# Probabilities times values: one matmul of 128 queries, or two of 64 queries each

**Profile.** One profiled execution on the slowest core, in us unless ns is written; L12 is line 12 of the kernel. 1 busy time (PEld: TensorE's weight loads), 2 busy tenths in 40 slices (PEclk: granted clock), 3 DMA queues, 4 the chain that ended last, 5 costly groups with the idle time before them and its releaser, 6 DMA issues.

```text
span 719.5 us, 13139 instructions
## 1 busy us (share of the span) xinstructions
PE 666.7 (93%) x4615; PEld 578.9 (80%) x4615; DVE 347.6 (48%) x918; ACT 298.4 (41%) x528; POOL 142.3 (20%) x189
## 2 busy tenths in 40 slices
PE   3787999999999999999997899999985999999997
PEld 2665888888888888888885788988774889899997
DVE  3645666666666666664165822212248824222222
ACT  2372454545454545443333334444311544433331
POOL 9416111111111111130001711112102200112110
PEclk9897999999999999999999899999996899999999
DMA  5140222222222223220000001021000000110010
GB/s 188 38 88 5 46 48 44 47 44 47 44 47 44 47 44 86 60 44 15 1 1 1 1 30 30 29 58 30 30 30 1 0 1 1 30 59 29 29 45 29
DMA packets 24128, 26.86 MB, mean 37 GB/s; under 512 B 5321, under 2 KB 18385, under 8 KB 24050
## 3 DMA queue, kind: packets, MB, share of 16 engines
q0 software_dynamic: 3840, 12.59, 8.5%
q1 hardware_dynamic: 20260, 13.90, 6.5%
HBM read 12.84 MB, written 1.05 MB: 19 GB/s over the span
## 4 chain that ended last, share of the span: by engine, by line
PE 85%; DVE 9%; ACT 2%; issue 1%; POOL 1%; DMA 0%; SPq 0%; DVEq 0%; ACTq 0%; POOLq 0%
PE bank L1190 18%; PE bank L1326 17%; PE bank L1093 7%; PE bank L1095 6%; PE bank L1094 6%; PE bank L1150 6%; PE bank L1171 6%; PE bank L1172 5%; PE bank L1465 4%; PE bank L1174 1%; PE bank L1152 1%; DVE ln L790 1%; DVE stats L779 1%; PE bank L1275 1%; PE bank L1087 1%
## 5 line engine op out<-in xcount | busy, mean ns | idle before, releaser
L1326 PEld LDWEIGHTS bank<-w,arena 128*128 128x128 f32 (+1 forms) x1088 | 136.1, 187 | 18.2 <-DVE arena L970 4.8
L1326 PE MATMUL bank<-w,arena 128*128 128x128 f32 (+1 forms) x1088 | 145.6, 279 | 4.9 <-DVE arena L970 4.1
L666 ACT ACTIVATE arena<-bank 128x512 f32<-128x512 f32 x192 | 92.2, 490 | 128.7 <-PE bank L1174 88.3
L1190 PE MATMUL bank<-arena 128*128 128x96 f32 x1152 | 144.9, 276 | 0.4 <-ACT arena L666 0.4
L1190 PEld LDWEIGHTS bank<-arena 128*128 128x128 f32 x1152 | 140.6, 193 | 4.2 <-issue 0.5
L829 DVE TENSOR_REDUCE max_part<-bank 128x1 f32<-128x512 f32 (+3 forms) x128 | 73.6, 588 | 33.8 <-PE bank L1150 18.6
L715 ACT ACTIVATE arena<-bank,b 128x512 f32<-128x512 f32 (+2 forms) x96 | 51.6, 545 | 72.9 <-PE bank L1095 72.8
L1150 PE MATMUL bank<-arena_r 128*128 128x512 f32 (+1 forms) x192 | 77.0, 412 | 3.7 <-DVE max_part L829 3.0
L1171 PE MATMUL bank<-arena_r 128*128 128x512 f32 x192 | 78.4, 408 | 1.8 <-DVE arena_r L841 1.4
L970 DVE SCALAR_TENSOR_TENSOR arena<-bank,wsel_f,arena 128x128 f32<-128x128 f32 (+1 forms) x72 | 25.0, 349 | 89.0 <-PE bank L1326 88.6
L1172 PE MATMUL bank<-arena_r 128*128 128x512 f32 x192 | 67.1, 350 | 0.0
(11 more groups left out here) (202 smaller groups left out, 1116.5 us busy)
## 6 DMA issues: line engine op xcount, KB each, us to landing
arena_r<-k_high_up POOLq DMA_DIRECT2D x32, 256.0 KB, 4.0
arena_r<-arena_r POOLq DMA_DIRECT2D x16, 256.0 KB, 2.9
w<-in_w_f SPq DMA_DIRECT2D x16, 256.0 KB, 2.8
w<-in_w_g SPq DMA_DIRECT2D x16, 256.0 KB, 2.8
inverse<-in_inverse SPq DMA_DIRECT2D x1, 896.0 KB
fwd_pair<-in_fwd_pair SPq DMA_DIRECT2D x1, 768.0 KB
w_head<-in_w_qk SPq DMA_DIRECT2D x8, 64.0 KB, 1.7
hidden<-h SPq DMA_DIRECT2D x1, 512.0 KB, 3.2
```

The costliest lines, as they stand in the source:

```text
L666: act.activation(p_t[:, s_first[c]:s_first[c] + width], st[c % 2][:, before:before + width], ACT.Exp, scale=DK ** -0.5).then_inc(probs_rea ...
L1190: mm = pe.matmul(pv[half][:, VW * (j % 4):VW * (j % 4 + 1)], p_t[:, at:at + P], v_head[b][:, i, :], start=(i == 0), stop=(i == j))
L1326: mm = pe.matmul(bank[2 + k % RING[layer]][0:rows, 0:D], hid[:, c, P * t:P * t + rows], w2[i][:, c, :], start=(c == 0), stop=(c == FC - 1))
```

**Old kernel.**

| what | before |
|---|---|
| median of 3 executions | 719.4 us (717.87 to 720.41) |
| span of the profiled execution | 719.5 us |
| TensorE matmul busy | 666.7 us (93%) |
| TensorE weight load busy | 578.9 us (80%) |
| VectorE busy | 347.6 us (48%) |
| ScalarE busy | 298.4 us (41%) |
| line 1190 on the chain that ended last | 18% of the span |
| all of TensorE on that chain | 85% of the span |
| granted TensorE clock, most slices of the span | 0.9 or more of full speed |

**Computes.**

```
q, k, v = jnp.split(qkv, 3, axis=-1)                  # 2 batches, 1024 tokens, 8 heads, 64 channels
attn = jnp.einsum('bihd,bjhd->bijh', q, k) * scale
attn = attn * mask - NEG * (1.0 - mask)               # causal
attn = jax.nn.softmax(attn, axis=2)
res = jnp.einsum('bijh,bjhd->bihd', attn, v)
```

**Change tried.** Each product of `weigh` is split by its 128 queries. Two matmuls of 64 weight columns write PSUM partitions 0 to 63 and 64 to 127. Both move the same values, 66 columns instead of 96: 64 channels, the ones and one column of zeros. VectorE reads the same 65 columns as before.

```diff
                 for i in range(j + 1):
                     c = chunk_of[half, i]
                     at = s_first[c] + P * j - s_chunks[c][2]
-                    mm = pe.matmul(pv[half][:, VW * (j % 4):VW * (j % 4 + 1)], p_t[:, at:at + P], v_head[b][:, i, :], start=(i == 0), stop=(i == j))
+                    for part_at in range(0, P, 64):
+                        mm = pe.matmul(pv[half][part_at:part_at + 64, VW * (j % 4):VW * (j % 4) + DK + 2], p_t[:, at + part_at:at + part_at + 64], v_head[b][:, i, 0:DK + 2], start=(i == 0), stop=(i == j))
                 if j % 4 == 3:
                     mm.then_inc(pv_done[half], 1)
```

**After the run.** Slower: a run takes 2.1% more time than it did.

| what | before | after |
|---|---|---|
| median of 4 executions | 719.9 us | 735.3 us (732.12 to 738.05) |
| ratio after to before, 95% interval | | 1.0207 (1.0179 to 1.0235) |
| span of the profiled execution | 719.5 us | 729.5 us |
| TensorE matmul busy | 666.7 us (93%) | 651.3 us (89%) |
| mean granted TensorE clock over the span | 0.964 | 0.938 |

The kernel became 2.1% slower.

The account below looks back on a forecast made before the run. TensorE was taken to bound the attention steps. Per step 1.6 + 0.6 - 0.6 = 1.6 us saved, less some waiting say 1.35 us, gave 21.6 us over 16 steps: 698 us, range 676 to 724.

Parts of the forecast that it names:

- The passes side by side: Split products of `weigh`: a pair of half passes needs about 0.057 us, saving 0.053 us per old pass.
- The products at the end of a step: Last 42 old passes of a step: could save 2.2 us, only 0.6 us counted because line 1150 needs the key copy.
- The earlier products and the switching: First 30 old passes of a step save 1.6 us; switching costs 0.1 us for each of about six groups.
- the rest becomes a wait: At line 1150: of the possible 2.2 us, what exceeds 0.6 us turns into waiting for the key copy.
- The other side: Loads or doubled instructions go one after the other, pair still 0.11 us; switching adds 9.6 us, 729 us; slower 0.21.

**Why the prediction was wrong.**

**The cause of the outcome.** The products at the end of a step became 2.0 us shorter, TensorE ran into the copy of the next step's keys and stood still for about 1.6 us in each step, and behind this idle time the granted clock fell to half for some us in 8 of 14 steps. At full clock a step took 18.04 us in place of 18.20; the half-clock stretches cost about 16 us over the 14 steps. Three measurements show it. With the wait filled by other work, and every product split as in the change, the kernel took 705.1 us at a clock of 1.00 in the steps. With the end of the step left unsplit there was no wait, a clock of 1.00 and 719.9 us, as before. And with no product split at all, but an idle time of 2.6 us put in the same place, the clock fell in every step and the kernel took 798.7 us.

**The passes side by side: right.** The prediction took the two halves of a product to run beside each other, at 0.057 us for a pair of passes in place of 0.110 for one whole pass. The product groups of a step hold 2 to 42 pairs, and each pair more takes 0.059 us (0.26 us for 2 pairs, 0.73 for 10, 2.61 for 42). The Trainium skill, TensorEngine Tiling (Array Packing), section Key Properties, says that tiles work independently and can load weights and multiply in parallel; this trace agrees, with 84 passes in 2.61 us.

**The products at the end of a step: 0.6 us was counted, 0.18 us came.** The prediction saw that the next step waits for the key copy, but guessed that the copy landed 0.6 us ahead of its use. It landed with about 0.1 us to spare: from the projection to the line that needs the copy it took 6.46 us before, with no wait, and 6.37 us after, with one. Of 2.00 us saved, 1.82 came back ahead of that line. This could have been read before. Each step issues two such copies, at lines 541 and 542, which the page puts together at 4.0 us in the median from issue to landing; the one of line 541, which is waited for, takes 3.3 us by itself. Issued at 317.05 it was there at about 320.4, some 0.2 us ahead of its use at 320.64, and a line that waits for it starts about 0.1 us behind the landing.

**The earlier products and the switching: 1.6 - 0.6 = 1.0 us a step was counted, nothing came.** The products of query tiles 0 to 4, 30 of the 72 old passes of a step, stand in five small groups. The prediction let each pass save its full 0.053 us and took off 0.1 us for leaving each group of pairs. But beside its 0.059 us for each pair, every group took about 0.14 us more, whatever its length: that of two old passes went from 0.20 to 0.26 us, that of ten from 1.08 to 0.73, and the five together saved 0.66 us. The rest of the step, where whole and split matmuls meet, grew by another 0.68 us. So the switching cost some 1.5 us a step over six groups, more than twice the 0.6 that was counted. With these groups alone split the kernel took 719.9 us, no change. The Trainium skill, TensorEngine Tiling (Array Packing), section Key Properties, says that a change of the tiling mode drains TensorE; the trace has about 0.14 us more inside each group of pairs and 0.11 us more around it.

**The step that failed: "the rest becomes a wait".** The prediction treated the wait as a gain not collected. With the measured terms above, that gives 0.18 + 0.66 - 0.68 = 0.16 us a step, or no change. The idle time had a price of its own, in the clock of the work behind it, about 16 us over 14 steps, and the prediction had no term for it. The Trainium skill, TensorE: Matmul & The Clock Gate, section What's actually happening, says that the clock is set by how busy TensorE has been of late; the runs agree, with a granted clock of 1.00 beside 1.3 us of idle time a step and 0.86 beside 2.6 us.

**The other side was foreseen with the wrong cause.** 729 us was named for two halves that go one after the other. They do not, and the time came out higher still.

**What stays open.** With the end of the step alone split the kernel took 727.4 us, with an equal wait of 1.6 us; the 7.9 us up to the whole change went with more half-clock time. In the profiled executions 3.2 of 8.3 us of this lie in the first step, ahead of any wait for a copy; why the clock was lower in the rest was not isolated. Nor was it shown whether the split passes, beside an idle time of the same length, add to the fall of the clock.

**What to carry to other kernels.**

Before an engine's work is made shorter, find what the next thing in its queue waits for and how long ahead of its use that arrives; here it was a DMA with 0.1 us to spare, and 1.8 of the 2.0 us saved in front of it were lost. On TensorE an idle time is not only the gain that was missed: it can put the work behind it at half clock, so a saving that turns into a wait can make the kernel slower. Take the saving together with an order that fills the wait: the same split passes, with two score chunks and two groups of products put ahead of the waiting line, gave 705.1 us in place of 735.3.

**What the runs showed of the hardware that was not expected.**

A periodic idle time of TensorE cost about its own length at 1.3 us in a step of 19.6 us (1.4 us more than without it, clock 1.00 all through), and more than its length at 2.6 us: the step then took 23.9 us, 5.7 us more than without the idle time. The fall does not come with the idle time but later: in the changed kernel TensorE idled until 295.6 us, worked some 2 us at a clock of 1.00, and only then was the clock at half, while TensorE was busy.

Two fp32 passes with 64 weight columns each, to opposite partition halves, took 0.059 us together at 66 columns moved, where one pass with 128 weight columns and 96 columns moved took 0.110 us. Each group of such pairs between whole matmuls took about 0.14 us more, and the work around it 0.11 us, so that groups of 2 to 10 old passes won nothing in sum.
